# A two-layer graph network kernel: H's bound by squares, weight halves a unit earlier, and another order of the first products

## The diff under test

ORDER7 begins with four products whose items need no sums: 1 and 2 of the first pair, 1 and 2 of the second. The third pair's product 1 stays after the second pair's product 7, and product 5 of the second pair comes between products 7 and 4 of the first. The high and low parts of the first four items are made in the last units of layer 0, and the order in which items are made later follows a list (`behind`). The maxima of H on VectorE are replaced by sums of squares on ScalarE, one activation a unit; ones times the 24 columns of sums gives their total, and a power of two above its root takes the place of the maximum's. The halves of the weights start a unit earlier (unit 5). The scale of W_self1 and the scale of the last sum are computed later, in phase 0. Not shown here are the buffers (`hsq`, four rows of `st` in place of two, `hdiag` gone) and the uses of those rows.

```diff
@@ -63,11 +63,12 @@
     HK = KT // 2
     ITEMS = 7
     SLOTS = 8
-    ORDER7 = [(0, 1)]
+    ORDER7 = [(0, 1), (0, 2), (1, 1), (1, 2)]
     for pair in range(IT):
-        last = pair == IT - 1
-        ORDER7 += [(pair, m) for m in ((5, 6, 3, 7, 2) if last else (2, 5, 6, 3, 7))]
-        ORDER7 += [(pair, 4)] if last else [(pair + 1, 1), (pair, 4)]
+        ORDER7 += [(pair, m) for m in ((5, 6, 3, 7, 2) if pair == IT - 1 else (5, 6, 3, 7) if pair == 0 else
+                                       (6, 3, 7) if pair == 1 else (2, 5, 6, 3, 7))]
+        ORDER7 += [(pair + 1, 1 if pair else 5)] if pair < IT - 1 else []
+        ORDER7 += [(pair, 4)]
     AT7 = {pm: e for e, pm in enumerate(ORDER7)}
     NP7 = len(ORDER7)
     SUMS = {5: 0, 6: 1, 3: 2, 7: 3}
...
@@ -81,6 +82,12 @@
         ROW7[AT7[pair, 4]] = 2 * pair + 1
     TORDER = (1, 2, 3, 7, 5, 6, 4)
     STEP7 = ((0, 1), (2, 3), (4, 5, 6), ())
+    START7 = 4
+
+    def behind(e):
+
+        return {0: (4,), 1: (5,), 2: (6, 7), 3: (8, 9), 4: (10, 11)}.get(e, (e + ITEMS,) if e + ITEMS < NP7 else ())
+
     TILES_B = [t for p in range(1, IT) for t in (p, p + IT)] + [0, IT]
     assert GT == KT == HOT == LOT and NR * RE == E and NP7 == ITEMS * IT and len(TORDER) == ITEMS
...
@@ -765,16 +771,16 @@
             with pe.Else():
                 neighbours(True)
-            pe.wait_ge(t_low, ITEMS * HK)
-
             def product(phase, e):
                 p, m = ORDER7[e]
                 b = 3 * (p % 2) + {1: 0, 6: 0, 7: 0, 4: 0, 2: 1, 5: 2, 3: 2}[m]
                 pe.wait_ge(item_low, NP7 * phase + e + 1)
                 if phase == 0:
+                    if p == 0:
+                        pe.wait_ge(t_low, ITEMS * (HK - 1) + TORDER.index(m) + 1)
                     if m == 1 and p >= 2:
-                        pe.wait_ge(z_low, 4 * (p - 1))
+                        pe.wait_ge(z_low, max(MADE7.index((p - 2, q)) for q in (2, 3, 7, 4)) + 1)
                     if m in (6, 3, 7):
                         pe.wait_ge(kept_ready, KEEP7.index((p, {6: 1, 3: 5, 7: 6}[m])) + 1)
                     if m == 4:
...
@@ -784,8 +790,8 @@
                         pe.wait_ge(y_acc, AT7[p - 2, 4] + 1)
                     if m in (6, 3, 7, 4):
                         pe.wait_ge(y_acc, AT7[p, {6: 1, 3: 5, 7: 6, 4: 7}[m]] + 1)
-                if phase == 0 and e < 3:
-                    pe.wait_ge(pre_ready, 3 * KT - 2 + e)
+                if phase == 0 and p == 0 and m in (1, 2, 5):
+                    pe.wait_ge(pre_ready, 3 * KT - 2 + b)
                 if phase == 1 and p == 1 and m == 1:
                     pe.wait_ge(y_ready, 2 * JT)
                 slot = ring[(NP7 * phase + e) % SLOTS]
...
@@ -799,9 +805,9 @@
             for e in range(NP7):
                 product(0, e)
-                if e == 0:
-                    pe.wait_ge(diag_ready, 4)
-                    pe.matmul(ps[:, 6, 0:P], ones[:], hdiag, start=True, stop=True).then_inc(diag_spread, 1)
+                if e == 1:
+                    pe.wait_ge(hsq_done, 3 * KT)
+                    pe.matmul(ps[:, 6, 0:3 * KT], ones[:], hsq[:], start=True, stop=True).then_inc(diag_spread, 1)
             def tile(n, with_rest):
...
@@ -966,6 +972,15 @@
                 act.activation(H[f][:, CO[n]:CO[n] + CH[n]], pre[:, n, 0:CH[n]], ACT.Relu,
                                bias=b0h[:, f:f + 1]).then_inc(h32_ready, 1)
+            def squares(v):
+
+                f, n = divmod(v, 3)
+                act.wait_ge(h32_ready, v + 1)
+                if v:
+                    act.wait_ge(hsq_done, v)
+                act.activation(ps[:, 7, 0:CH[n]], H[f][:, CO[n]:CO[n] + CH[n]], ACT.Square,
+                               accum_out=hsq[:, v:v + 1]).then_inc(hsq_done, 1)
+
             def t_item(phase, k, i):
                 m = TORDER[i]
...
@@ -1007,18 +1022,24 @@
             for f in range(KT):
                 for n in range(3):
                     unit(f, n)
-                    q = 3 * f + n - 6
-                    for k in {(0, 0): (0,), (0, 1): (1,), (1, 0): (2,), (1, 1): (3,)}.get((f, n), ()):
+                    if 3 * f + n:
+                        squares(3 * f + n - 1)
+                    u, q = 3 * f + n - 6, 3 * f + n - 5
+                    for k in {(0, 0): (0,), (0, 1): (1,), (0, 2): (2,), (1, 0): (3,)}.get((f, n), ()):
                         weight_sums(0, k, unread)
-                    if q >= -2 and q % 2 == 0 and q < 2 * KT - 2:
-                        ws1_sums(q // 2 + 1)
+                    if u >= -2 and u % 2 == 0 and u < 2 * KT - 2:
+                        ws1_sums(u // 2 + 1)
                     if q == 0:
                         act.wait_ge(scale_ready, 4)
+                    if (f, n) == (KT - 2, 2):
+                        act.wait_ge(h32_ready, 3 * HK)
+                        item(0, 0)
+                    if (f, n) == (KT - 1, 0):
+                        act.wait_ge(h32_ready, 3 * f + 1)
+                        for e in range(1, START7):
+                            item(0, e)
                     for i in STEP7[q % 4] if 0 <= q < 4 * HK else ():
                         t_item(0, q // 4, i)
-                    if f == KT - 1 and n == 0:
-                        act.wait_ge(h32_ready, 3 * HK)
-                        item(0, 0)
             def z_item(i):
...
@@ -1029,19 +1050,15 @@
                 else:
                     act.wait_ge(c_made, MADE3.index((p, m)) + 1)
                 if i == 0:
-                    act.wait_ge(scale_ready, 6)
+                    act.wait_ge(scale_ready, 5)
                 act.activation(z1[0][:, t, half], ps[:, 3 * (p % 2), :] if m == 4 else made[MADE3.index((p, m)) % 2],
                                ACT.Copy,
                                scale=c("s_z1")).then_inc(z_high, 1)
-            act.wait_ge(h32_ready, 3 * KT)
+            squares(3 * KT - 1)
             act.wait_ge(h_tail_zero, 1)
-            for e in range(1, ITEMS):
-                item(0, e)
             for e in range(NP7):
                 p, m = ORDER7[e]
-                if e + ITEMS < NP7:
-                    item(0, e + ITEMS)
                 if m in (1, 5, 6):
                     act.wait_ge(product_done, e + 1)
                     if p:
...
@@ -1050,7 +1067,10 @@
                                    ACT.Copy).then_inc(kept_ready, 1)
                 else:
                     z_item(MADE7.index((p, m)))
-
+                for g in behind(e):
+                    item(0, g)
+
+            act.wait_ge(scale_ready, 6)
             for k in range(HK):
                 for i in range(ITEMS):
                     t_item(1, k, i)
...
@@ -1209,6 +1230,16 @@
                                        ALU.bitwise_and))
                 link(dve.reciprocal(c("r_" + name), c("p_" + name)))
+            def root2(name, source):
+
+                root = c("t_" + name).bitcast(I32)
+                link(dve.tensor_scalar(c("t_" + name), source, 2.0 ** -80, None, ALU.max))
+                link(dve.tensor_scalar(root, root, 23, None, ALU.logical_shift_right))
+                link(dve.tensor_scalar(root, root, 127, None, ALU.add))
+                link(dve.tensor_scalar(c("p_" + name).bitcast(I32), root, 1, 23, ALU.logical_shift_right,
+                                       ALU.logical_shift_left))
+                link(dve.reciprocal(c("r_" + name), c("p_" + name)))
+
             def scale(name):
                 n = ORDER.index(name)
...
@@ -1382,16 +1407,12 @@
                                   ALU.max, ALU.mult).then_inc(deg_read, 1)
             dve.wait_ge(deg_read, 3)
-            def hmax(f, n):
-
-                dve.wait_ge(h32_ready, 3 * f + n + 1)
-                dve.tensor_reduce(hmx[:, 3 * f + n:3 * f + n + 1], H[f][:, CO[n]:CO[n] + CH[n]], AX.X,
-                                  ALU.max).then_inc(hmax_done, 1)
-
             def unit(f, n):
                 v = 3 * f + n
                 dve.wait_ge(unit_ready, v + 1)
+                if v >= 3:
+                    dve.wait_ge(h32_ready, v - 2)
                 dve.tensor_tensor(pre[:, n, 0:CH[n]], ps[:, n, 0:CH[n]], dinvbc[:, CO[n]:CO[n] + CH[n]],
                                   ALU.mult).then_inc(dsum, 1)
                 dve.wait_ge(dsum, v + 1)
...
@@ -1467,48 +1490,38 @@
                         d = dinvbc[:, CO[n]:CO[n] + CD[n]]
                         link(dve.reciprocal(d, d))
                     unit(f, n)
-                    if 3 * f + n:
-                        hmax(*divmod(3 * f + n - 1, 3))
                     if (f, n) == (0, 2):
                         inverse_columns()
-                    if (f, n) == (1, 2):
+                    if (f, n) == (1, 1):
                         dve.wait_ge(max_done, 2 * HK)
                         tensor_max("wn1", KT, MC["wn1"])
-                    if (f, n) == (2, 0):
+                    if (f, n) == (1, 2):
                         scale("wn1")
                         signal(scale_ready)
```

(94 more changed lines are left out.)

## The program it belongs to

```python
def _sage_layer(h, edge_src, edge_dst, deg_inv, W_self, W_neigh, b):
    msg = h[edge_src]
    agg = jax.ops.segment_sum(msg, edge_dst, num_segments=h.shape[0])
    mean = agg * deg_inv[:, None]
    return h @ W_self + mean @ W_neigh + b
...
h = jax.nn.relu(_sage_layer(x, src, dst, deg_inv, W_self0, W_neigh0, b0))
out = _sage_layer(h, src, dst, deg_inv, W_self1, W_neigh1, b1)
return _layernorm(x + out)
```

## The kernel as it stood

| what | value |
|---|---|
| time, median of 3 runs | 642.81 us (642.50 to 643.07) |
| the profiled execution: its own time, its span | 640.37 us, 638.7 us |
| busy share TensorE, VectorE, ScalarE, GpSimd | 95%, 73%, 47%, 22% |
| chain that ended last: TensorE, VectorE, DMA, ScalarE | 75%, 16%, 3%, 2% |
| products (line 795), TensorE busy | 133.2 us in 600 matmuls and 53.4 us in 240 |
| neighbour sums of layer 0 (line 737), TensorE busy | 84.7 us in 480 matmuls |

### Its profile

The page is one execution under the profiler, slowest core; times in us unless marked ns, Lnnn a source line. Parts: engine busy times, 40 slices in busy tenths (PEclk is TensorE's granted clock), DMA queues, the critical chain, the costliest instruction groups (busy, mean ns, idle before and its releaser), DMA issues.

```text
span 638.7 us, 11808 instructions
## 1 busy us (share of the span) xinstructions
PE 607.6 (95%) x3288; PEld 312.6 (49%) x3288; DVE 464.0 (73%) x1212; ACT 297.1 (47%) x532; POOL 137.7 (22%) x353
## 2 busy tenths in 40 slices
PE   3789999999999999999999799999999999999995
PEld 2644554455566566555555344444444444444442
DVE  7898689986666665397999977673286689676754
ACT  5674745533354445035776544443223312355543
POOL 4003445543445555100000000000043242000000
PEclk9899999999999999999999899999999999999999
DMA  8706000000000000354541100000525532611102
GB/s 330 275 9 256 1 2 1 0 2 1 2 1 0 0 0 1 99 201 164 160 136 34 35 1 0 2 0 2 183 113 198 197 126 68 231 67 66 67 41 85
DMA packets 14992, 50.36 MB, mean 79 GB/s; under 512 B 2488, under 2 KB 2648, under 8 KB 14944
## 3 DMA queue, kind: packets, MB, share of 16 engines
q1 hardware_dynamic: 14832, 49.57, 21.9%
q10 hardware_dynamic: 112, 0.20, 0.1%
HBM read 40.45 MB, written 9.31 MB: 78 GB/s over the span
## 4 chain that ended last, share of the span: by engine, by line
PE 75%; DVE 16%; DMA 3%; ACT 2%; issue 2%; SPq 1%; ACTq 0%; DVEq 0%
PE ps L795 25%; PE ps L698 16%; PE ps L670 15%; PE ps L832 14%; PE ps L590 3%; DMA ws<-in_L_gnn_W_neigh 2%; DVE xz L1444 2%; DVE scratch L1395 2%; DVE hmx L1388 2%; DVE wn L328 2%; DVE scratch L1402 1%; DVE xz L1227 1%; SPq L402 1%; DVE wn L1452 1%; DVE table L1468 1%
## 5 line engine op out<-in xcount | busy, mean ns | idle before, releaser
L795 PE MATMUL ps<-xz,wn 128*128 128x512 f16 x600 | 133.2, 382 | 5.9 <-DVE wn L1452 4.3
L522 POOL TENSOR_TENSOR A<-A,scratch 128x70 int32 x320 | 103.2, 343 | 148.1 <-ACT scratch L862 144.6
L670 PE MATMUL ps<-wn,xz 128*128 128x512 f16 x480 | 112.9, 379 | 2.8 <-DVE wn L328 1.4
L698 PE MATMUL ps<-xz,ws 128*128 128x420 f16 (+1 forms) x576 | 113.1, 339 | 0.1
L1199 DVE TENSOR_SCALAR lohot<-iota_lo,table 125x128 f16<-125x128 f16 x320 | 85.2, 266 | 32.7 <-PE ps L590 32.3
L862 ACT ACTIVATE scratch<-ps 128x280 uint16<-128x280 f32 x160 | 63.7, 403 | 95.1 <-PE ps L590 71.5
L795 PEld LDWEIGHTS ps<-xz,wn 128*128 128x128 f16 x600 | 58.8, 98 | 78.0 <-issue 7.9
L1201 DVE TENSOR_SCALAR scratch<-iota_q,table 125x140 f16<-125x140 f16 x320 | 86.7, 271 | 0.1
L737 PE MATMUL ps<-A,zh 128*128 128x420 f16 (+1 forms) x480 | 84.7, 340 | 0.0
L832 PE MATMUL ps<-wn,A 128*128 128x512 f16 x200 | 75.9, 379 | 0.0
L832 PE MATMUL ps<-ws,A 128*128 128x512 f16 x200 | 75.8, 379 | 0.0
(11 more groups left out here) (210 smaller groups left out, 656.0 us busy)
## 6 DMA issues: line engine op xcount, KB each, us to landing
ws<-in_L_gnn_W_neigh SPq DMA_DIRECT2D x16, 512.0 KB, 4.5
zh<-in_x SPq DMA_DIRECT2D x9, 512.0 KB, 7.7
scratch<-in_x SPq DMA_DIRECT2D x9, 512.0 KB, 3.4
ws<-in_L_gnn_W_neigh SPq DMA_DIRECT2D x4, 1024.0 KB, 16.8
ws<-in_L_gnn_W_self SPq DMA_DIRECT2D x4, 1024.0 KB, 8.7
ws<-in_L_gnn_W_self SPq DMA_DIRECT2D x8, 512.0 KB, 3.7
wn<-in_L_gnn_W_self SPq DMA_DIRECT2D x8, 512.0 KB, 4.9
partial<-scratch SPq DMA_DIRECT2D x8, 512.0 KB, 3.0
```

The costliest lines, as they stand in the source:

```text
L522: pool.tensor_tensor(a, a, stage32[0:TP, r, k], ALU.add).then_inc(chunk_added[k], 1)
L670: ins = pe.matmul(ps[0:TP, 2 * r + half, :], lhs(a, k, t), w[:, k, b, half * HD:(half + 1) * HD], start=(k == 0 and a == 0 and b == 0), st ...
L698: ins = pe.matmul(ps[:, b, 0:CH[n]], ws[:, k, a, bass.ds(f * P, P)], xT[h][:, k, CO[n]:CO[n] + CH[n]], start=(k == 0 and a == 0 and h == 0 ...
L795: ins = pe.matmul(ps[:, b, :], slot[:, k, a, :], Tm[m][:, k, w, :], start=(m in (1, 2, 5) and k == 0 and a == 0 and w == 0), stop=(k == HK ...
```

## Measured

The edit saved 1.1% of the run time.

The changed kernel took 636.02 us, median of 4 runs (634.75 to 636.97), against 642.94 us for the kernel before on the same chip (4 runs, 642.50 to 643.34). The ratio is 0.9894, 95% interval 0.9876 to 0.9912. That is 6.9 us. The profiled execution took 634.75 us, with a span of 633.0 us.

A forecast was written before the change was run, and what follows sets the result against it. TensorE was taken as the bound, with losses at the handover from neighbour matmuls to first products. Idle time, clock and spread loss, and two waits total 6.5 us: 642.8 - 6.5 + 0.3 = 636.6 us, range 635.0 to 640.0.

The forecast's parts named there:

- The maxima cost nothing: Neighbour units: TensorE is busy all 15.00 us, so taking H's maxima (about half a microsecond a unit) from VectorE shortens nothing by itself.
- ScalarE's load: Neighbour units: squares of about 0.64 us each raise ScalarE from some 10.5 to about 13.2 us in 15, costing nothing.
- the strongest way to a slower kernel: Neighbour units: ScalarE falls behind, VectorE waits for it, TensorE stalls 8 us or more: about 645 us; chance of slower 0.06.
- 4.32 us of idle time: Handover: TensorE idles 4.32 us after the neighbours, waiting for the first item's low part; forecast to go.
- 1.0 us for the clock and the spread matmul: First six microseconds of products: granted clock 0.78 and the spread matmul lose about 1.0 us; the clock should not fall afterwards.
- waits of 0.69 and 0.45 us: Between the first products: TensorE waits for the copy to the kept tile and for items needing sums; both forecast to go.
- 0.3 us kept back: Allowance of 0.3 us added to the forecast time for a leftover wait.
- The 23 matmuls: First six microseconds of products: 23 matmuls at the steady 0.216 us would take 5.0 us, so about 1.0 us is lost.
- four items without sums let each product buy time for the next sums: First products: four items' parts can be ready before 355.7 us; each product, 12 matmuls or 2.6 us, covers the next sums.
- H's scale: H's scale chain is finished between products, with some 2.5 us of other products behind it.
- The second set of products: It starts a pair earlier on rows fetched from DRAM; the seven items ahead were expected to absorb this.

## Looking back

### Why the prediction was right

The forecast was 636.6 us in a range of 635.0 to 640.0 us, faster; measured were 636.02 us against 642.94 us.

**The main cause.** The gain is TensorE time won at one place, between the last neighbour sum of layer 0 and the end of the first 35 products: that stretch took 98.13 us before and 91.38 us after, 6.75 us of the 6.9 us. Two things make most of it. First, the high and low parts of the first items (an item is a product's left operand) exist before the neighbour sums end: the idle time before the first product went from 4.32 to 0.44 us. Second, VectorE and ScalarE no longer make all seven first items before they look after the first results: the additions of results, the scale for H's f16 parts and the copies of results come between the items.

The runs can be put in a row. With two items ready early, the squares, the earlier weight halves and the later scales, but with the old order of products and the old order of work on both helpers, the stretch took 95.07 us, 3.06 us less than before (639.83 us in time). With the new order of work on the helpers as well it took 92.03 us, 3.04 us less again (636.80 us). With the new order of the products too, which is the changed kernel, it took 91.38 us, 0.65 us less. A fourth run took only the early parts away from the changed kernel: with no low part made before the last unit the stretch took 93.04 us and the kernel 637.18 us, so they are worth 1.66 us there, where the squares already leave a start gap of 1.90 us. The early start needs the new order of work to pay in full; the new order pays without the early parts. What it is worth on the old kernel alone, with the maxima on VectorE, no run shows. In times, the intervals of the runs with 637.18 and 636.80 us overlap that of the changed kernel (ratios to before 0.9917, 0.9910 and 0.9894), so 1.66 and 0.65 us rest on one trace each. The step between 639.83 and 636.80 us is clear in time as well (ratios 0.9955 and 0.9910, intervals apart); of its 3.04 us in the trace, 0.46 us is idle time before the first product, which the helpers' order does not explain.

**"The maxima cost nothing" was right for this kernel, and half right as an argument.** The prediction said that VectorE at 14.76 us of 15 bounds nothing, as TensorE was busy for all 15, so that taking the maxima away shortens nothing by itself, and that the squares cost nothing as long as ScalarE keeps up. With the maxima put back on VectorE (busy for 14.76 us again) and all else changed, the kernel took 636.15 us. With the squares as the only change to the old kernel it took 642.40 us, ratio 0.9997. But there the time stayed for another reason than full rows: relieved of the maxima, VectorE had the first item ready sooner, and the first product started 1.95 us after the neighbours instead of 4.32 us; a later wait took the gain back. At the edge of a full stretch the helper's load did count.

**ScalarE's load was estimated well.** About 13.2 us of work in 15 was forecast; the trace shows 12.64 us there and 13.58 us in the busiest stretch (290 to 305 us). A square is two rows, 0.50 us for the activation and 0.18 us for reading the accumulator, about the 0.64 us taken from the Relu. TensorE stayed at 15.00 us, so the strongest way to a slower kernel, in which ScalarE falls behind and TensorE stalls for 8 us, did not happen.

**The sum was right in total, less so in its terms.** It was 4.32 us of idle time, 1.0 us for the clock and the spread matmul, and waits of 0.69 and 0.45 us, with 0.3 us kept back. The idle time fell by 3.88 us: 0.44 us stays, where 0.3 us was kept back. The products took 93.80 us from first to last before (453.79 - 359.99) and 90.94 us after (447.51 - 356.57), 2.86 us less; without the two waits of 1.14 us, 1.7 us are left, where the prediction had 1.0 us. Two rows of the kernel before, the spread's matmuls and the products' behind them, show what it missed (start, duration, engine, line, operation):

```profile
363.89 0.38 PE L804 MATMUL ps<-lohot,ones 128*128 128x128 f32 x2
...
364.11 7.93 PE L795 MATMUL ps<-xz,wn 128*128 128x512 f16 x36
```

The 23 matmuls that it counted in six microseconds include the two short ones of the spread, which take 0.22 us together. The 21 others would take 4.5 us at 0.216 us each, so 1.5 us of the six are lost, not 1.0 (0.13 us of it, for the new spread, stays after the change). The rest is at the two waits: from 364.11 to 372.74 us there are 36 matmuls (7.78 us) and 0.69 us of idle time, and 0.16 us more, and about the same again at the other wait; a matmul is listed with 0.38 us but takes 0.216 us of a full stream, so idle time counted from its listed end comes out 0.16 us short.

**What the prediction gave the wrong weight, and where it was lucky.** It said that four items without sums let each product buy time for the next sums, and treated the two later waits as small, independent terms of 0.69 and 0.45 us that go with the new order of products. It also read the wait of 0.45 us as one for an item that needs a sum; its releaser is the addition of product 7's result (line 1534). The order of products was worth 0.65 us: with the old one and the new order of work on the helpers, the wait for the copy of product 5's result was gone, and one of 0.51 us for that addition stayed. And the waits were not independent of the start. In the old order of work the result of product 2 waits for low parts on VectorE, and the copy of product 5's result waits for that on ScalarE; TensorE waited only 0.69 us for it because it had started late and at a low clock. With the squares alone TensorE reached that wait 3.79 us sooner after the neighbours' end and the copy came 1.56 us sooner, so the wait became 2.92 us; the granted clock fell behind it (24 matmuls in 7.03 us instead of 5.34 us, 1.7 us lost), and the kernel gained nothing in time. With an early start but the old orders the kernel took 639.83 us, and the forecast by adding up gaps would have been 3 us off. It held because the change also reordered the helpers' work, which the prediction named only for H's scale: that part of its total was luck. The Trainium skill, page "Perfetto Trace Analysis", section on the tensor engine instruction, says that the vector and scalar engines' queues are strictly first in, first out, while TensorE may pull weight loads ahead. The traces agree: with the old order of work the copy of product 5's result is issued at 371.38 us, after two activations that it doesn't need (370.07 and 370.84 us).

**Two smaller points.** The second set of products was expected to absorb its earlier use of rows from DRAM, and did as far as the trace shows: TensorE was busy for all of 85.00 us from 540 to 625 us. The weight halves a unit earlier were given no term, rightly: with them from unit 6 again the kernel took 635.05 us (ratio 0.9890, 0.9860 to 0.9921), which the noise does not tell apart from the changed kernel.

### What to carry to other kernels

When a wait of the critical engine is taken away, read which later waits its lateness covered: shift the engine's start in the timeline by the gain and see whether each result it needs is there by then. If not, look at what stands ahead of that result in the queue of the helper that makes it, and put what the critical engine needs first ahead of what it needs later; here this was worth more (up to 3.04 us) than the order of the products (0.65 us) and than moving 24 reductions to another engine (636.15 us without it, 636.02 us with it). To compare traces whose starts vary, measure from the event where the change begins to act.

### What the runs showed of the hardware

- The granted clock after a wait differed: after 2.92 us of idle time (the old kernel with the squares alone) 24 matmuls took 7.03 us, with a mean granted clock of 0.81 in that stretch; after 2.35 us, in the run with the old order of products and of the helpers' work, 24 took 5.34 us. After the 4.32 us before the first product of the old kernel 12 matmuls took 4.06 us instead of 2.75 us, and the stretch from 360 to 366 us had 0.78. The Trainium skill, page "TensorE: Matmul & The Clock Gate", section "Wait — 56ns, not 53.3ns?", gives 426.7 ns from start to start of matmuls of 512 columns at 1.2 GHz and 215.7 ns at 2.4 GHz. The traces agree: 72.68 us for 336 matmuls is 216 ns, and weight loads in the slow stretch behind the wait of 2.92 us follow each other in 0.43 us.
- Six matmuls into the second set of products TensorE stands still with no releaser that the profile shows: 1.09 us before the change, 1.53 us after it, 1.03 to 1.74 us in the other runs. It was there in every run; what causes it stays open.
- The neighbours' end varied by 2.56 us between profiled executions (355.66 to 358.22 us), and all of it is there already when the panels of layer 0 start (37.72 and 40.28 us). Here 0.2% is 1.3 us, so a difference under a microsecond was read from the handover rather than from the times.
